# Masks read from PSUM, other mask engines per head, and a new order of the end, in a graph attention kernel

**Trace summary.** How to read it: one execution, slowest core, us unless ns; L and a number is a source line. 1 busy time by engine, 2 the same in 40 slices (tenths; PEclk the granted TensorE clock), 3 DMA queues, 4 the chain that set the end, 5 groups by cost and what they waited for, 6 DMA issues and landing times.

```text
span 52.0 us, 1778 instructions
## 1 busy us (share of the span) xinstructions
PE 43.3 (83%) x687; PEld 31.7 (61%) x687; DVE 35.7 (69%) x115; ACT 30.9 (59%) x63; POOL 24.0 (46%) x26
## 2 busy tenths in 40 slices
PE   0999899999996999979999979999999789934000
PEld 0318775747692786956986867885687558813000
DVE  3501859759639789999999999997060793356940
ACT  0055808443429989698499597593498994042200
POOL 4700000490092979849459399099089930000000
PEclk9999999999999999999999999999999999999955
DMA  0599998991000110110101101100000000000041
GB/s 0 100 371 363 295 255 195 385 338 72 0 13 0 7 1 0 1 13 0 1 0 1 20 0 1 1 13 0 0 0 13 0 0 0 0 0 0 0 150 52
DMA packets 6087, 3.46 MB, mean 66 GB/s; under 512 B 3136, under 2 KB 5440, under 8 KB 6080
## 3 DMA queue, kind: packets, MB, share of 16 engines
q1 hardware_dynamic: 5360, 2.64, 18.5%
q10 hardware_dynamic: 720, 0.72, 5.6%
HBM read 3.08 MB, written 0.26 MB: 64 GB/s over the span
## 4 chain that ended last, share of the span: by engine, by line
PE 65%; DVE 17%; ACT 8%; issue 4%; DVEq 0%; ACTq 0%
PE ps_s L582 13%; PE ps_u L511 13%; PE ps_u L602 10%; DVE probs L429 7%; ACT probs L289 6%; PE ps_u L502 5%; PE ps_s L566 5%; PE ps_s L505 4%; PE ps_s L508 4%; DVE y_sb L466 3%; PE ps_s L691 2%; PE ps_s L602 2%; DVE masked L410 2%; DVE stats L454 2%; PE ps_u L613 2%
## 5 line engine op out<-in xcount | busy, mean ns | idle before, releaser
L258 POOL TENSOR_TENSOR probs<-probs,adj_t_sb 128x512 int32<-128x512 int32 x15 | 19.3, 1307 | 7.2 <-ACT probs L289 7.2
L410 DVE CUSTOM_DVE_ANT_0 masked<-ps_u,mask_max 128x512 bf16<-128x512 f32 x32 | 20.4, 683 | 2.9 <-PE ps_u L511 1.5
L289 ACT ACTIVATE probs<-ps_s 128x512 f32<-128x512 f32 x29 | 15.2, 600 | 5.2 <-PE ps_s L582 5.2
L511 PE MATMUL ps_u<-k_sb,q_sb 32*128 32x512 f32 (+1 forms) x80 | 15.9, 528 | 0.2 <-ACT k_sb L305 0.2
L582 PE MATMUL ps_s<-q_sb,k_sb 32*128 32x128 f32 x160 | 9.1, 280 | 0.0
L582 PEld LDWEIGHTS ps_s<-q_sb,k_sb 32*128 32x128 f32 x160 | 8.1, 186 | 0.4 <-issue 0.4
L429 DVE SCALAR_TENSOR_TENSOR probs<-mask_t,probs 128x512 f32<-128x512 bf16 x6 | 7.4, 1226 | 0.2 <-ACT probs L289 0.2
L511 PEld LDWEIGHTS ps_u<-k_sb,q_sb 32*128 32x128 f32 x80 | 5.7, 184 | 2.7 <-issue 2.3
L602 PE MATMUL ps_u<-probs,v_ones 128*32 128x128 f32 x160 | 5.4, 275 | 0.7 <-DVE peak L410 0.7
L242 POOL TENSOR_SCALAR mask_t<-adj_t_sb 128x512 bf16<-128x512 int32 x1 | 1.9, 1929 | 7.6 <-DMA adj_t_sb<-adj_t 7.6
L582 PE MATMUL ps_s<-qs,k_sb 32*128 32x128 f32 x72 | 5.2, 278 | 0.0
(11 more groups left out here) (82 smaller groups left out, 50.7 us busy)
## 6 DMA issues: line engine op xcount, KB each, us to landing
adj_sb<-adj SPq DMA_DIRECT2D x4, 256.0 KB, 7.9
adj_t_sb<-adj_t SPq DMA_DIRECT2D x2, 512.0 KB, 8.3
q_sb<-peak SPq DMA_DIRECT2D x20, 0.5 KB, 2.0
qin_sb<-qin ACTq DMA_DIRECT2D x1, 256.0 KB, 4.4
kin_sb<-kin ACTq DMA_DIRECT2D x1, 194.0 KB, 3.1
qin_sb<-qin SPq DMA_DIRECT2D x1, 129.5 KB, 2.9
kin_sb<-kin SPq DMA_DIRECT2D x1, 128.0 KB, 3.1
vin_sb<-vin ACTq DMA_DIRECT2D x1, 128.0 KB, 6.3
```

The source lines that it names most:

```text
L258: nc.gpsimd.tensor_tensor(p, p, adj_t_sb[:, :, tile(m // 2)], ALU.mult).then_inc(pool_masked, 1)
L289: nc.scalar.activation(probs[:, m, g, :, :], score_bank(m, g)[:].rearrange("p (t b) -> p t b", t=NT), ACT.Exp, scale=SCALE).then_inc(exped, 1)
L410: nc.vector.tensor_tensor_reduce(masked[:, g, :], bank_of(m, g)[:], mask_max[:, m // 2, :], 1.0, FLOOR, ALU.add, ALU.max, to).then_inc(uni ...
L511: return nc.tensor.matmul(bank_of(m, g)[:, cols], q_sb[strip(g), m % 2, tile(m // 2)], k_sb[strip(g), m % 2, cols], start=True, stop=True)
```

**Old kernel.**

| | before |
|---|---|
| median of three runs | 54.08 us (54.07 to 54.16) |
| the profiled execution: time, span | 53.82 us, 52.0 us |
| TensorE busy | 43.3 us (83% of the span) |
| VectorE busy | 35.7 us (69%) |
| ScalarE busy | 30.9 us (59%) |
| GpSimd busy | 24.0 us (46%) |
| chain that ended last, by engine | TensorE 65%, VectorE 17%, ScalarE 8%, issue 4% |

**Reference program.**

```
msg = h_neigh[None, :, :] + E[edge_types]        # edge_types == adjacency == adj
q = (x @ Wq.T + bq).reshape(Bt, H, DH)
k = (msg @ Wk.T + bk).reshape(Bt, Bn, H, DH)
v = (msg @ Wv.T + bv).reshape(Bt, Bn, H, DH)
scores = einsum('bhd,bnhd->bhn', q, k) / sqrt(DH)
scores = where(adj == 0, -1e9, scores)
attn = where(adj == 0, 0.0, softmax(scores, axis=-1))
out = einsum('bhn,bnhd->bhd', attn, v).reshape(Bt, d) @ Wo.T + bo
return _layernorm(x + out)
```

**Change tried.** For the heads that VectorE masks, ScalarE now leaves the exponentials in their PSUM bank, and VectorE reads them there and writes the masked ones to SBUF; the next macro's scores of that head wait for VectorE's mask instead of the exponential. VectorE masks head 1 of macros 1 to 4 alone: macro 5's head 1 goes to GpSimd, macro 7's head 0 to TensorE, macro 6's head 3 from GpSimd to TensorE; in macro 1 GpSimd takes head 0 and TensorE head 2. The last macro's peaks are turned in another bank. At the end VectorE instead of ScalarE copies the first part's turned-back rows; the first part's residual and projection come before the last macro's values; and its moments and finishing steps come before those of the other two parts.

```diff
--- before.py
+++ after.py
@@ -47,8 +47,9 @@
 
 HEADS = [2, 3, 0, 1]
 
-POOL_HEADS = [[3, 1]] + [[2, 3]] * (MACROS - 2) + [[2]]
-DVE_HEADS = [[]] + [[1]] * (MACROS - 3) + [[], [0]]
+
+POOL_HEADS = [[3, 1], [3, 0], [2, 3], [2, 3], [2, 3], [2, 3, 1], [2], [2]]
+DVE_HEADS = [[], [1], [1], [1], [1], [], [], []]
 
 
 def by_pe(m, g):
@@ -134,7 +135,8 @@
         summed = sem("summed")
         o_copied = [sem(f"o_copied{m}") for m in range(MACROS)]
         o_turned, inverted, o_ready = sem("o_turned"), sem("inverted"), sem("o_ready")
-        back_turned, back_ready = sem("back_turned"), sem("back_ready")
+        back_turned = sem("back_turned")
+        back_ready = [sem(f"back_ready{part}") for part in range(len(PARTS))]
         projected = sem("projected")
         stats_ready, aggregated = sem("stats_ready"), sem("aggregated")
         std_ready, rstd_ready = sem("std_ready"), sem("rstd_ready")
@@ -174,7 +176,7 @@
             return [ps_u[0], ps_u[3], ps_s[2], ps_u[1]][g] if m == LASTM else ps_s[g]
 
         def peaks_place(m):
-            return {0: ps_s[0], 1: slot(2), LASTM: ps_u[0]}[m][:, 0:P]
+            return {0: ps_s[0], 1: slot(2), LASTM: slot(LASTM)}[m][:, 0:P]
 
         def sum_of(m):
             return (slot(m + 3) if m < 4 else [bank_of(LASTM, 1), ps_s[3], ps_s[0], ps_s[1]][m - 4])[:, 0:P]
@@ -286,8 +288,9 @@
             def exp(m):
                 for g in HEADS:
                     act.wait_ge(scored[g], m + 1)
-                    nc.scalar.activation(probs[:, m, g, :, :], score_bank(m, g)[:].rearrange("p (t b) -> p t b", t=NT),
-                                         ACT.Exp, scale=SCALE).then_inc(exped, 1)
+                    s = score_bank(m, g)[:].rearrange("p (t b) -> p t b", t=NT)
+                    to = s if g in DVE_HEADS[m] else probs[:, m, g, :, :]
+                    nc.scalar.activation(to, s, ACT.Exp, scale=SCALE).then_inc(exped, 1)
 
             def copy_o(m):
                 act.wait_ge(summed, m + 1)
@@ -298,7 +301,7 @@
                 act.wait_ge(back_turned, part + 1)
                 nc.scalar.activation(o_back[:, tiles.start:tiles.stop, :],
                                      back_bank[part][:, 0:P * len(tiles)].rearrange("p (i b) -> p i b", b=P),
-                                     ACT.Copy).then_inc(back_ready, 1)
+                                     ACT.Copy).then_inc(back_ready[part], 1)
 
             act.wait_ge(k_proj, 1)
             act.wait_ge(bias_ready, 1)
@@ -343,7 +346,6 @@
                     mask_for_scores(3)
             exp(LASTM - 1)
             exp(LASTM)
-            copy_back(0)
             act.wait_ge(eps_ready, 1)
             nc.scalar.activation(one[:], eps[:], ACT.Sqrt).then_inc(tables_loaded, 1)
 
@@ -425,8 +427,8 @@
             def mask_probs(m, g):
                 dve.wait_ge(mask_t_ready[m // 2], 1)
                 dve.wait_ge(exped, QUAD * m + HEADS.index(g) + 1)
-                p = probs[:, m, g, :, :]
-                nc.vector.scalar_tensor_tensor(p, mask_t[:, :, tile(m // 2)], BIG, p, ALU.add,
+                s = score_bank(m, g)[:].rearrange("p (t b) -> p t b", t=NT)
+                nc.vector.scalar_tensor_tensor(probs[:, m, g, :, :], mask_t[:, :, tile(m // 2)], BIG, s, ALU.add,
                                                ALU.min).then_inc(dve_masked, 1)
 
             def normalise(part):
@@ -448,6 +450,13 @@
                 dve.wait_ge(summed, m + 1)
                 nc.vector.tensor_scalar(o_sb[:, m, :], sum_of(m), guard[:], None, ALU.add).then_inc(o_copied[m], 1)
 
+            def copy_back(part):
+                tiles = PARTS[part]
+                dve.wait_ge(back_turned, part + 1)
+                nc.vector.tensor_copy(o_back[:, tiles.start:tiles.stop, :],
+                                      back_bank[part][:, 0:P * len(tiles)].rearrange("p (i b) -> p i b", b=P)
+                                      ).then_inc(back_ready[part], 1)
+
             def moments(part):
                 dve.wait_ge(projected, part + 1)
                 for i in PARTS[part]:
@@ -478,18 +487,19 @@
                 if p == LASTM:
                     normalise(0)
                     add_peaks(LASTM)
-                mask_probs(p - 2, 1)
+                for g in DVE_HEADS[p - 2]:
+                    mask_probs(p - 2, g)
             copy_o(5)
-            mask_probs(LASTM, 0)
+            copy_back(0)
             copy_o(6)
+            moments(0)
             normalise(1)
             normalise(2)
-            moments(0)
-            moments(1)
-            moments(2)
             invert_deviation(0)
             finish(0)
             finish(1)
+            moments(1)
+            moments(2)
             invert_deviation(1)
             finish(2)
             invert_deviation(2)
@@ -534,6 +544,8 @@
                     pe.wait_ge(k_act, 2)
                 if m == 1:
                     pe.wait_ge(unit_maxed[0], 3)
+                if m == LASTM:
+                    pe.wait_ge(o_ready, 1)
                 for g in range(QUAD):
                     last = nc.tensor.matmul(peaks_place(m)[strip(g), :], turn_peak[:, n, strip(g)], ident32[:],
                                             start=True, stop=True)
@@ -549,10 +561,10 @@
                     else:
                         for u in range(QUAD):
                             pe.wait_ge(unit_maxed[u], MACROS)
-                        if g == 0:
-                            pe.wait_ge(shifted, len(TURNED))
                         if g == 1:
                             pe.wait_ge(o_copied[4], 1)
+                elif m and g in DVE_HEADS[m - 1]:
+                    pe.wait_ge(dve_masked, done_by(DVE_HEADS, m - 1))
                 elif m:
                     exp_done(m - 1, g)
                 else:
@@ -618,7 +630,7 @@
                 if part == 0:
                     exp_done(LASTM, 3)
                 elif part == 1:
-                    pe.wait_ge(back_ready, 1)
+                    pe.wait_ge(back_ready[0], 1)
                 else:
                     pe.wait_ge(o_copied[5], 1)
                 for n, i in enumerate(PARTS[part]):
@@ -632,7 +644,7 @@
             def residual(part):
                 pe.wait_ge(xb_ready, 1)
                 if part == 0:
-                    pe.wait_ge(o_ready, 1)
+                    pe.wait_ge(shifted, len(TURNED))
                 elif part == 1:
                     pe.wait_ge(o_copied[6], 1)
                 else:
@@ -640,7 +652,7 @@
                 add_residual(PARTS[part].start)
 
             def project(part):
-                pe.wait_ge(back_ready, part + 1)
+                pe.wait_ge(back_ready[part], 1)
                 for i in PARTS[part]:
 
                     if i > PARTS[part].start:
@@ -709,14 +721,14 @@
             scores(LASTM - 1, HEADS)
             turn_peaks(LASTM)
             mask_scores(LASTM)
-            residual(0)
             scores(LASTM, HEADS)
             values(5)
             turn_back(0)
             values(6)
+            residual(0)
+            project(0)
+            values(LASTM)
             turn_o(1)
-            values(LASTM)
-            project(0)
             turn_o(2)
             turn_back(1)
             residual(1)
```

**Predicted.** TensorE, with hardly any slack, was taken to set the pace in the middle steps. The terms -0.7 - 0.5 + 0.54 - 1.42 = -2.08 us led from 54.08 to 52.0 us, range 51.2 to 53.1 us.

**After the run.** Faster: a run takes 3.2% less time than it did.

| | before | after |
|---|---|---|
| median | 54.08 us (53.9 to 54.16, four runs) | 52.45 us (52.14 to 52.71, four runs) |
| ratio to before | | 0.9682, 95% interval 0.9638 to 0.9726 |
| the profiled execution: time, span | 53.82 us, 52.0 us | 52.51 us, 50.7 us |

The account below looks back on a forecast made before the run.

Parts of the forecast that it names:

- The first part's moments, deviation and finishing steps leave the chain, -1.42 us: At the end: statistics (0.40 us), deviation (0.29 us) and two finishing steps (0.73 us) run during TensorE's last work, -1.42 us.
- The waits of the values go with a shorter mask, -0.7 us: Middle steps: VectorE's mask read from PSUM takes about 0.7 us, not 1.53 us; TensorE's waits for VectorE go, -0.7 us.
- The other side: Middle steps: PSUM does not shorten the mask, head 1's next scores wait, +3.4 us, about 55.4 us; slower given 0.04.
- Macro 1's mask matmul no longer waits for the third exponential, -0.5 us: Macro 1: TensorE's mask matmul waits for ScalarE's first exponential instead of the third, so a 0.5 us wait goes.
- Two more mask matmuls on TensorE, +0.54 us: Macros 6 and 7: two added mask matmuls on TensorE at 0.27 us each, +0.54 us.
- TensorE's work at the end stays the same: At the end: the first part's projection is only moved ahead of the last values, so TensorE's work there is unchanged.

**Why the sum was right, and where its terms were not.**

The time fell mainly because of the new order of the end: TensorE projects the first part (the first two of the four row tiles) ahead of the last values, and VectorE takes that part's moments and finishing steps at once, while TensorE still works. With the end's order put back on all engines, and the changed masks kept, the trace from macro 0's mask matmuls to the last finishing step was 1.35 us longer than after (35.98 against 34.63 us), of the 1.95 us by which the change shortens that stretch (36.58 us before). With VectorE's order at the end alone put back it was 1.53 us longer (36.16 us); that kernel took 53.89 us, and its ratio to the kernel before, run beside it, was 0.9991 (0.9933 to 1.0049). What follows goes by that stretch, since the start of a run varies by more than some of these terms. A macro is 128 target rows and four of the eight heads; there are eight, 0 to 7.

**"The first part's moments, deviation and finishing steps leave the chain, -1.42 us": right, 1.35 us.** The mechanism is a line of two queues: ScalarE does the first part's deviation ahead of the other parts' copies, so a late moment on VectorE holds up the copies and with them TensorE's last projections (0.66 us of idle time with VectorE's order put back); and the two finishing steps, 0.73 us, stood between the last moments and the last outputs. That 1.35 lies so near to 1.42 is partly luck. More left the chain than was named: with the end's order put back, its chain also holds the aggregations of the first part's moments (0.23 us) and one more part's statistics and aggregation (0.19 and 0.18 us). And what came into the chain was not in the sum: TensorE's turning back of the other parts and their residuals (0.33, 0.45 and 0.12 us), which had run beside VectorE's moments. TensorE's new order, with the copy on VectorE, gains nothing by itself: with them, and VectorE's order as before, the stretch took 36.16 us, with all three as before 35.98 us. Moving the projection ahead of the last values delays those values, and here it paid only with a VectorE that uses the early projection at once. Whether VectorE's order would gain without TensorE's was not run.

**"The waits of the values go with a shorter mask, -0.7 us": right in cause, 0.54 us in size, and 0.38 us of that shown to be the mask's.** Between macro 0's and macro 4's values the time fell from 15.04 to 14.50 us. VectorE's mask takes 0.685 us on average when it reads the exponentials from PSUM. With the masks in SBUF again, and all else as after, they took 0.81 to 1.44 us and that stage 14.88 us, so 0.38 us of the 0.54 come from the place of the mask alone; where the other 0.16 us come from stays open. Part of the 0.38 us goes over GpSimd, which the prediction does not name: one of GpSimd's operations took 1.72 us behind a mask in SBUF, 1.28 us otherwise, and TensorE waited 0.31 us for it. The other side, that TensorE would now be held by the mask because the next scores need its bank, did not come: in the list of waits after, TensorE has none for the mask.

**"Macro 1's mask matmul no longer waits for the third exponential, -0.5 us": wrong, 0.04 us.** The wait went, and the time did not. From macro 0's mask matmuls to macro 0's values it took 5.95 us before and 5.91 us after; with macro 1's heads given back to their engines the 0.51 us wait returned and the stretch grew by 0.04 us. Soon behind that matmul TensorE comes to macro 1's scores, and these need VectorE's sum of peaks and query, which is ready 3.90 us after macro 0's mask matmuls either way. The step that failed was to count a wait in the list as a gain without looking at what its engine needs next.

**"Two more mask matmuls on TensorE, +0.54 us": right.** Between macro 4's and macro 5's values the kernel with the end's order undone took 5.36 us, the one before 4.87 us: +0.49 us.

**"TensorE's work at the end stays the same": incomplete, the sum left out 0.50 us.** The kernel with the end's order put back, and so only the masks changed, came from macro 5's to macro 7's values in 3.04 us (39.11 to 42.15), the one before in 3.54 us (39.26 to 42.80). Of that, 0.30 us lie behind macro 6's values (1.38 against 1.68 us), where before TensorE waited 0.23 us for VectorE's mask of the last macro, and 0.20 us ahead of them (1.66 against 1.86 us), where GpSimd had one head more of macro 6 to mask and began its next operation at 40.8 us, 0.3 us ahead of these values. No run parts these two, so their causes are read from the trace only. The prediction left both out of its sum.

The terms sum to -1.35 - 0.54 - 0.05 + 0.49 - 0.50 = -1.95 us against the -2.08 us forecast (the 0.05 us is macro 1's term in the kernel with the end's order put back, 5.90 against 5.95 us). That the sum came out is luck in part: a gain that was not there and a gain that was not seen, of the same size, cancelled. That the median fell by 1.63 us only, to 52.45 and not to 52.0 us, is by the traces a matter of the first 14 us, where the code is the same: macro 0's mask matmuls began at 13.40 us in the trace before and at 14.13 us in the one after. In the trace after, the projection of the second set of queries had to wait for its input:

```profile
7.88 0.49 PE L518 MATMUL ps_s<-qin_sb 128*128 128x128 f32 x2 [0.63 <-DMA qin_sb<-qin]
```

That input landed 6.2 us after its issue, against 4.4 us before. In the traces of the four experiments, whose start is the same code too, the mask matmuls began at 13.35 to 14.36 us. The landing is not the whole of it: with VectorE's masks in SBUF the mask matmuls began at 14.09 us though that projection waited for no input; there TensorE's own matmuls ahead of it were longer (two of 128x256 at 5.2 us took 1.06 us, against 0.60 us before), and why stays open. That the late start is scatter and not a cost of the change is read from these traces; no run was made to test it.

**What to carry to other kernels.**

A sum that comes out can hold terms that do not: check each by a stage of its own. Before a wait in the list is counted as a gain, look for the next thing that the waiting engine needs, and when that is ready. At the end of a kernel follow each engine's queue in order: a short step that waits (here a deviation of 0.29 us on ScalarE) holds up everything behind it, and a producer that is moved early may pay only if its consumer is moved as well (here 36.16 us without, 34.63 us with). When pieces leave a chain, look for the pieces that take their place. Where the start of a kernel varies from run to run, compare stages from a fixed point behind it, not spans.

**What the runs showed of the hardware.**

VectorE's mask with both tensor inputs in SBUF did not finish before GpSimd's running operation did. Two lines of the timeline before, GpSimd's two operations in a row and VectorE's mask:

```profile
22.77 2.51 POOL L258 TENSOR_TENSOR probs<-probs,adj_t_sb 128x512 int32<-128x512 int32 x2 [0.90 <-ACT probs L289]
...
24.78 1.04 DVE L429 SCALAR_TENSOR_TENSOR probs<-mask_t,probs 128x512 f32<-128x512 bf16 x1
```

GpSimd ends at 25.28 us and the mask at 25.82 us, 0.54 us later. The next pairs of before ended at 29.05 and 29.59 us and at 32.48 and 33.03 us: 0.54 and 0.55 us later, though the masks were 1.40 and 1.08 us long. The mask that had no GpSimd operation running when it began took 0.68 us. It went the other way too: GpSimd's operation that began at 37.87 us, 0.06 us behind that mask, took 1.76 us, and the two behind it 1.28 and 1.29 us. With one input in PSUM all four took 0.68 to 0.69 us, each of them within a stretch in which GpSimd worked. The Trainium skill, "SBUF — State Buffer", section "Who interferes with whom", states that a VectorE instruction with two SBUF inputs contends with a GpSimd instruction that reads SBUF, and its section "Summary: rules for kernel authors" that the second of the two to issue is blocked until the first finishes; the traces agree, with the 0.54 us above and the 1.76 us of GpSimd's.

ScalarE's exponentials were no faster into PSUM than into SBUF: 0.612 us on average for the four, 0.599 us for 25 others, all read from PSUM. The Trainium skill, "ScalarE: Activation LUTs", section "Step-by-step: what each stage is for", calls PSUM the faster destination; at this size no run here shows it, and the measurement decides.
